# Expert tiles from the first position of the closing step, three halves in two positions, with the last chunk routed inside that step

### What is the reference?

```python
x = x + attention(layernorm(x), ctx, ctx, Wq, Wk, Wv, Wo, valid_lens)
f = layernorm(x).reshape(4096, 128)
expert = argmax(f @ centroids.T, axis=1)
alpha = sigmoid(sum(f * centroids[expert], axis=-1))
h = layernorm(f) * gamma[expert] + beta[expert]
y = f + relu(h @ W1[expert].T + b1[expert]) @ W2[expert].T + b2[expert]
x = x + alpha * y + (1 - alpha) * f
```

### Which lines change?

The tiles' halves begin at position 0 of step 10, three in two positions for the 16 positions of that step and one in each position after it. The two transposes ahead of tile 0 and its first fetch of w1 come at position 15 of step 9; tile 1 is transposed into another bank (`z_bank`). Chunk 7's end is drawn together inside step 10 (features at position 8, their transposes at 9, scores at 10, choice at 10 to 12, places at 13 to 15), and step 11 as a step of its own is gone. The first table is built two positions sooner and names 17 tiles, not 16; the second is built at positions 15, 0 to 3 in five places, not seven. On GpSimd, chunk 5's scatter comes ahead of chunk 6's residual and second normalisation, chunk 6's ahead of chunk 7's, and chunk 7's after 5 stores, not 7. On SyncE, four of the eight padding writes follow the loads of tiles 17 to 20.

```diff
-    NEARLY = 16
+    NEARLY = 17
...
-    STEPS = NCH + 4
+    STEPS = NCH + 3
     FFN_FROM = NCH + 2
-    UP_AT = 4
-    TABLE_AT = 24
-    BEFORE_LAST_SCATTER = 7
-
-    def ffn_tile(k, pos):
-
-        n = POS * (k - FFN_FROM) + pos - UP_AT
-        return (n // 2, n % 2) if 0 <= n < 2 * (NTILE + 1) else (None, None)
+    EARLY_AT = 8
+    LATE_AT = {(NCH + 2, 15): (0,), (NCH + 3, 0): (1, 2), (NCH + 3, 1): (3,), (NCH + 3, 2): (4,), (NCH + 3, 3): (5, 6)}
+    LAST_TAIL = NCH + 2
+
+    def halves_at(k, pos):
+
+        n = POS * (k - FFN_FROM) + pos
+        lo, hi = (3 * n // 2, 3 * (n + 1) // 2) if n < POS else (n + POS // 2, n + POS // 2 + 1)
+        return [(h // 2, h % 2) for h in range(lo, hi) if h < 2 * (NTILE + 1)] if n >= 0 else []
...
+        def z_bank(i):
+
+            return pj_bank if i == 1 else pv_bank[:, i % 2]
...
+            def pad(experts):
+                for e in experts:
+                    row = sp.value_load(pad_place[0:1, e:e + 1], min_val=0, max_val=E * ROOM - P)
+                    sp.dma_start(routed[bass.ds(row, P), :], empty[:, :]).then_inc(s["padded"], 16)
+
             sp.wait_ge(s["pad_ready"], 1)
-            for e in range(E):
-                row = sp.value_load(pad_place[0:1, e:e + 1], min_val=0, max_val=E * ROOM - P)
-                sp.dma_start(routed[bass.ds(row, P), :], empty[:, :]).then_inc(s["padded"], 16)
+            pad(range(4))
             sp.wait_ge(s["scattered_late"], 16 * (B - CB * ROUTED_EARLY))
             sp.wait_ge(s["table_ready"], 2)
             for i in range(NEARLY, NTILE):
+                if i == NEARLY + 4:
+                    pad(range(4, E))
                 if i == SURELY_FULL:
                     sp.wait_ge(s["padded"], 16 * E)
                 load_tile(i)
...
-            for k in range(NCH, NCH + 3):
-                step(k // 2, k % 2)
+            step(NCH // 2, 0)
...
-            for i in range(BEFORE_LAST_SCATTER):
+            route_vars(NCH - 2)
+            pool.wait_ge(s["scattered"], 16 + 16 * CB * (NCH - 3))
+            scatter(NCH - 3, 1)
+            residual(NCH - 2, 0, waited=True)
+            normalise_again(NCH - 2, 0, waited=True)
+            store(0)
+            route_vars(NCH - 1)
+            scatter(NCH - 2, 0)
+            residual(NCH - 1, 1)
+            normalise_again(NCH - 1, 1)
+            for i in range(1, 5):
                 store(i)
-            step(NCH // 2 + 1, 1)
-            for i in range(BEFORE_LAST_SCATTER, NTILE):
+            scatter(NCH - 1, 1)
+            for i in range(5, NTILE):
                 store(i)
...
             def up(i):
                 if i == 0:
                     pe.wait_ge(s["zT_ready"], 2)
+                    pe.wait_ge(s["exp_done"], CREDIT + SLOTS * NCH - 1)
...
             def ffn(k, pos):
-                i, half = ffn_tile(k, pos)
-                if (k, pos) == (FFN_FROM, UP_AT - 1):
+                if (k, pos) == (FFN_FROM - 1, POS - 1):
                     turn_z(0)
                     turn_z(1)
-                if half == 0 and i < NTILE:
...
+                for i, half in halves_at(k, pos):
+                    if half == 0 and i < NTILE:
...
-                    if tail and pos == FT:
+                    if tail and pos == (9 if known and k == LAST_TAIL else FT):
                         pe.wait_ge(s["feats_ready"], k - 2)
...
-                    if tail and pos == 14:
+                    if tail and pos == (10 if known and k == LAST_TAIL else 14):
                         pe.wait_ge(s["fT_ready"], k - 2)
...
+                    if known and (k, pos) == (LAST_TAIL, 13):
+                        ranks(NCH - 1)
-                    if known and (k, pos) == (ROUTED_EARLY + 3, 9):
+                    if known and (k, pos) == (ROUTED_EARLY + 3, EARLY_AT):
                         count_rows(ROUTED_EARLY)
-                    if known and (k, pos) == (STEPS - 1, 7):
+                    if known and (k, pos) == (LAST_TAIL, 15):
                         count_rows(NCH)
-                    if known and k >= FFN_FROM:
+                    if known and k >= FFN_FROM - 1:
                         ffn(k, pos)
...
+                    if known and (k, pos) in ((LAST_TAIL, 11), (LAST_TAIL, 12)):
+                        choose(NCH - 1, 2 * pos - 21)
+                        choose(NCH - 1, 2 * pos - 20)
...
-                    if tail and pos == 7:
+                    if tail and pos == (6 if known and k == LAST_TAIL else 7):
                         row_stats(k - 3, (3,))
                         moments(k - 3)
...
+                    if known and k == LAST_TAIL and pos >= 13:
+                        placing(NCH - 1, (NCH - 1) % 2, pos - 13)
-                    if tail and pos == 10:
+                    if tail and pos == (8 if known and k == LAST_TAIL else 10):
                         normalise_rows(k - 3)
...
-                    if known and k == ROUTED_EARLY + 3 and pos >= 10:
-                        early_table(pos - 10)
-                    if known and k >= FFN_FROM:
-                        if POS * (k - FFN_FROM) + pos in range(TABLE_AT, TABLE_AT + 7):
-                            late_table(POS * (k - FFN_FROM) + pos - TABLE_AT)
+                    if known and k == ROUTED_EARLY + 3 and 0 <= pos - EARLY_AT < 6:
+                        early_table(pos - EARLY_AT)
+                    if known:
+                        tables(k, pos)
+                    if known and k >= FFN_FROM - 1:
                         ffn(k, pos)
```

More of the change, by code:

```diff
@@ L454, in route_vars, with residual @@
                 assert NPL == len(steps)
-            def residual(c, buf):
-                if not (isinstance(c, int) and c == 0):
+            def residual(c, buf, waited=False):
+                if not (isinstance(c, int) and c == 0 or waited):
                     pool.wait_ge(s["scattered"], 16 + 16 * CB * (c - 1))
@@ L461, in residual, with normalise_again @@
                 pool.tensor_tensor(rows[buf][:, :, D:2 * D], feats[:, :, :], x_all[:, bass.ds(CB * c, CB), :], ALU.add).then_inc(s["residual_ready"], 1)
-            def normalise_again(c, buf):
-                if not (isinstance(c, int) and c == 0):
+            def normalise_again(c, buf, waited=False):
+                if not (isinstance(c, int) and c == 0 or waited):
                     pool.wait_ge(s["scattered"], 16 + 16 * CB * (c - 1))
@@ L592, in turned_z @@
                     act.wait_ge(s["up_done1"], i - 3)
-                act.activation(zT[i % 4], pv_bank[:, i % 2, D:2 * D], ACT.Copy).then_inc(s["zT_ready"], 1)
+                act.activation(zT[i % 4], z_bank(i)[:, D:2 * D], ACT.Copy).then_inc(s["zT_ready"], 1)
             def hidden(i, e):
@@ L613, in ffn @@
                     turned_z(1)
-                if half == 0 and i < NTILE:
[L615 to L622, removed]
+                for i, half in halves_at(k, pos):
+                    if half == 0 and i < NTILE:
+                        if i + 1 == NEARLY:
+                            act.wait_ge(s["table_ready"], 2)
+                        if i + 1 < NTILE:
+                            tile_experts[i + 1] = tile_expert_of(i + 1)
+                            fetch_w1(i + 1, tile_experts[i + 1])
+                        hidden(i, tile_experts.pop(i))
+                    if half == 1 and i + 2 < NTILE:
+                        turned_z(i + 2)
             def step(t, r):
@@ L683, in step @@
                         max_rows(k - 2, 1, r)
-                    if pick and pos == 3:
-                        act.wait_ge(s["best_ready"], k - 3)
+                    if pick and pos == 3 or known and (k, pos) == (LAST_TAIL, 12):
+                        act.wait_ge(s["best_ready"], k - 3 + (pos == 12))
                         act.activation(gate_e[:, :, :], best[:, :, :], ACT.Exp, scale=-1.0).then_inc(s["gate_exp"], 1)
-                    if tail and pos == FT:
+                    if tail and pos == (9 if known and k == LAST_TAIL else FT):
                         act.wait_ge(s["fT_done"], k - 2)
@@ L882, in placing @@
                     if not (isinstance(c, int) and c == 0):
-                        dve.wait_ge(s["scattered"], 16 + 16 * CB * (c - 1))
+                        dve.wait_ge(s["scattered"], 16 + 16 * CB * (c if isinstance(c, int) and c == NCH - 2 else c - 1))
                     dve.wait_ge(s["place_step"], 2 * c + 2)
@@ L1000, in ffn, with tables @@
             def ffn(k, pos):
[L1001 to L1012, removed]
+                for i, half in halves_at(k, pos):
+                    if half == 0 and i < NTILE:
+                        if i == 0:
+                            dve.wait_ge(s["table_ready"], 1)
+                            dve.wait_ge(s["b2_in"], 16)
+                        if i == NEARLY:
+                            dve.wait_ge(s["table_ready"], 2)
+                        tile_experts[i] = expert_of(i)
+                        hidden(i, tile_experts[i])
+                    if half == 1 and i >= 1:
```

(50 more changed lines are left out.)

### Where does the old version spend its time?

How to read it: one execution, slowest core, us unless ns; L and a number is a source line. 1 busy time by engine, 2 the same in 40 slices (tenths; PEclk the granted TensorE clock), 3 DMA queues, 4 the chain that set the end, 5 groups by cost and what they waited for, 6 DMA issues and landing times. The chain is left out here.

```text
span 357.5 us, 10043 instructions
## 1 busy us (share of the span) xinstructions
PE 288.7 (81%) x3063; PEld 234.1 (65%) x3063; DVE 254.5 (71%) x797; ACT 207.1 (58%) x516; POOL 156.9 (44%) x182
## 2 busy tenths in 40 slices
PE   1164878698889989989989898986689978999990
PEld 0143668567667767667667576753479967999980
DVE  6569536558788898898898988959447766666650
ACT  0461524477585775866867566566246753777750
POOL 8459601011035146164273470727217776455542
PEclk9995767589999999999999999999569998999996
DMA  5968977535464556565557262010244144544000
GB/s 121 282 217 223 205 246 230 96 125 163 113 210 116 134 184 173 180 165 155 183 135 218 109 168 71 16 59 13 76 113 131 68 166 123 150 129 129 30 10 0
DMA packets 64717, 48.56 MB, mean 136 GB/s; under 512 B 8385, under 2 KB 59886, under 8 KB 64672
## 3 DMA queue, kind: packets, MB, share of 16 engines
q1 hardware_dynamic: 56496, 38.62, 39.1%
q0 software_dynamic: 2832, 6.50, 5.2%
q10 hardware_dynamic: 5344, 2.89, 3.1%
HBM read 27.45 MB, written 21.00 MB: 136 GB/s over the span
## 5 line engine op out<-in xcount | busy, mean ns | idle before, releaser
L1059 DVE TENSOR_REDUCE neg_max<-s_bank 128x4 f32<-128x512 f32 x128 | 86.8, 684 | 17.9 <-PE s_bank L1264 17.1
L637 ACT ACTIVATE e_ring<-st_bank 128x512 f32<-128x512 f32 x128 | 75.2, 598 | 31.7 <-PE st_bank L1254 25.7
L1264 PE MATMUL s_bank<-k_stack,q_stack 97*128 97x128 bf16 x512 | 51.7, 226 | 7.3 <-DMA k_stack<-mask_scr 5.1
L1254 PE MATMUL st_bank<-q_stack,k_stack 100*128 100x256 bf16 x256 | 49.9, 277 | 4.2 <-DMA q_stack<-m_scr 2.7
L1264 PEld LDWEIGHTS s_bank<-k_stack,q_stack 97*128 97x128 bf16 x512 | 40.5, 102 | 13.7 <-DMA k_stack<-mask_scr 5.2
L1177 PE MATMUL pv_bank<-w2T,w_stage 128*128 x312 | 42.6, 280 | 4.0 <-DVE w_stage L982 4.0
L1233 PE MATMUL pv_bank<-e_ring,v_blk 128*32 128x128 f32 x1024 | 42.0, 283 | 0.0
L1177 PEld LDWEIGHTS pv_bank<-w2T,w_stage 128*128 128x128 f32 x312 | 38.3, 193 | 5.3 <-issue 5.2
L982 DVE TENSOR_SCALAR w_stage<-s_bank,b1T 128x128 f32<-128x128 f32 x78 | 23.9, 346 | 24.6 <-issue 14.5
L483 POOL TENSOR_TENSOR q_parts<-q_rest,q_parts 128x512 bf16<-128x512 f32 x8 | 9.3, 1157 | 65.8 <-ACT q_parts L648 65.8
L477 POOL DMA_INDIRECT routed<-rows,place x32 | 31.6, 987 | 13.2 <-issue 7.7
(11 more groups left out here) (201 smaller groups left out, 601.5 us busy)
## 6 DMA issues: line engine op xcount, KB each, us to landing
q_stack<-q_scr SPq DMA_DIRECT2D x32, 192.0 KB
k_stack<-k_scr SPq DMA_DIRECT2D x16, 384.0 KB
q_stack<-routed SPq DMA_DIRECT2D x37, 130.0 KB, 2.1
q_scr<-q_parts SPq DMA_DIRECT2D x8, 384.0 KB, 3.5
k_scr<-k_parts SPq DMA_DIRECT2D x8, 384.0 KB, 2.3
ctx_in<-in_ctx_dram SPq DMA_DIRECT2D x8, 256.0 KB, 2.9
w_stage<-in_L_ffn_W_dram SPq DMA_DIRECT2D x8, 256.0 KB, 5.3
q_scr<-q_parts SPq DMA_DIRECT2D x8, 256.0 KB, 3.5
```

The source lines that it names most:

```text
L637: act.activation(e_ring[:, pos % 4], st_bank[:, pos % 2], ACT.Exp).then_inc(s["exp_done"], 1)
L1059: dve.tensor_reduce(neg_max[:, (pos // 4) % 2, SG * (pos % 4):SG * (pos % 4 + 1)], s_bank[:, pos % 2], AX.X, ALU.max, negate=True).then_in ...
L1254: last = pe.matmul(st_bank[:, pos % 2, 2 * j:2 * j + 2, :], k_stack[r][0:MROWS, 2 * g + j, S * b:S * (b + 1)], q_stack[r][0:MROWS, 2 * g + ...
L1264: last = pe.matmul(s_bank[:, pos % 2, j, :], q_stack[(r + 1) % 2][0:KROWS, pr, j % 2, S * b:S * (b + 1)], k_stack[(r + 1) % 2][0:KROWS, pr ...
```

### How long did it take before?

| before | |
|---|---|
| time, median of 3 runs | 357.04 us (356.75 to 360.54) |
| the profiled execution: its own time, its span | 359.25 us, 357.5 us |
| busy: PE, DVE, ACT, POOL | 288.7, 254.5, 207.1, 156.9 us |
| PE busy and its granted clock, 250 to 255 us | 3.84 us, 0.68 |
| the same, 255 to 260 us | 2.32 us, 0.50 |
| the same, 260 to 265 us | 4.48 us, 0.50 |
| the same, 265 to 270 us | 4.99 us, 0.95 |
| the same, 290 to 300 us | 6.69 us, 0.83 |
| the same, 310 to 320 us | 10.00 us, 1.00 |
| two w1 matmul groups that follow each other on the chain | 303.26 and 305.16 us |

### Did it help?

The kernel now needs 1.0% more time.

The changed kernel took 362.86 us (median of 12 runs, 359.63 to 366.79); beside it the kernel before took 359.05 us (median of 12 as well, 354.57 to 361.42, among them the three runs given above). The ratio is 1.0104, with an interval from 1.0068 to 1.014: slower by 1%, where 353.3 us and a gain of 1% were forecast. Executions of either kernel differ by several microseconds, so the stretch that the change touches is read from the traces.

What follows compares the result with a forecast made beforehand. Limits in turn: the first tile's wait for its rows, VectorE building the second table and that table's load, then TensorE at 1.90 us a tile. 2.5 + 2.9 - 1.7 = 3.7 us, 357.04 to 353.3 us, between 348.8 and 358.5.

Steps and rivals of the forecast that it cites:

- Tiles start 2.5 us earlier: Before the first tile: chunk 5's scatter, put ahead of two POOL operations, lets the first loads start earlier; 2.5 us gained.
- The second table's load gives 2.9 us back: At the second table's first load: an extra early tile hides 1.9 us more, half the padding leaves the queue; 2.9 us gained.
- The end of chunk 7's attention costs 1.7 us among the tiles: Behind the first transposes: work done before during the first load's wait is now paid among the tiles; about 1.7 us lost.
- The way to the other side: Chunk 7's routing, tiles and table crowd VectorE; TensorE waits at features, scores, ranks, table later: 360 us; over 1% slower 0.16.

### Why was the prediction wrong?

**The main cause.** The change is slower by 1.04% (0.68% to 1.4%) because the early start of the tiles, 2.41 us, is paid for with new waits of TensorE: 4.80 us where 0.43 stood, for VectorE at three steps of the last chunks' routing, and 2.08 us where 0.54 stood, for tile loads. Two parts of the change stand out: GpSimd's new order, which stretches the wait for the last chunk's choice of expert to 2.24 us, and padding writes in the middle of the load queue, behind which a tile waited. With those two parts alone put back, chunk 7's residual and second normalisation ahead of chunk 6's scatter and all padding ahead of the loads, the choice was waited for 0.73 us and no late load at all, and the slowdown was gone: a median of 358.55 us beside 361.02 of the kernel before, and a ratio of 0.982 (0.974 to 0.989, from two executions of six against eight), where the changed kernel has 1.010. How much each part weighs is not shown. Put back singly they took 1.5 us off the choice and 1.4 us off the loads in the trace, but the times of these two kernels, 1.0071 (0.9985 to 1.0157) and 1.0025 (0.9907 to 1.0143) of the kernel before, fit with none of the slowdown left as well as with all of it. Nor are they the only way out: with both left as changed, but chunk 7's routing at its old positions and one half of a tile in each position, the choice was waited for 0.17 us and the ratio was 1.0009 (0.9975 to 1.0043).

**Tiles start 2.5 us earlier, since the scatter that they wait for stands ahead of two GpSimd operations: right.** Measured from a matmul that both kernels run ahead of all that was moved (the rank matmul of chunk 5, called the common matmul here), tile 0 started 2.41 us earlier; with the scatter moved alone in the kernel before, 2.33 us.

**The second table's load gives 2.9 us back: wrong, the step that failed most.** TensorE's waits for loads rose by 1.5 us. There was little to get: the load and the issue before it lay on the chain that ended last, but TensorE had matmuls to run meanwhile and stood still for that load only 0.54 us in the kernel before. And the sum counted one more early tile against the time of one load and not what the load queue issues afterwards: after four loads came four padding writes, 1.1 us each, and the next load started 5.7 us after the one before it, at 1.9 us a tile. The table's last operation also started 2.2 us later after the common matmul (59.81 us against 57.61), as eleven tiles, not nine and a half, now stood ahead of the last chunk's count. Where the table came 5.6 us earlier, with one half of a tile in each position, tile 20 came only 1.0 us earlier.

**The end of chunk 7's attention costs 1.7 us among the tiles: mis-sized by what it left out.** The sum put the waits for VectorE at nothing. The matmuls of that end did move among the tiles, but the larger cost lay in TensorE's in-order waits for VectorE: 1.17 us at chunk 6's ranks, 1.39 at chunk 7's features and 2.24 at its choice, 4.80 us where the kernel before had 0.43. The first came in every kernel whose tiles started at position 0 (0.97 to 1.17 us) and in none that started at position 4 (0.17). The second comes with the close order, chunk 7's routing drawn together in step 10: put alone into the kernel before, it raised that wait from 0.26 to 1.39 us. The third needs the close order and GpSimd's order at once. With the close order alone the choice was waited for 0.20 us, and that kernel was as fast as before (0.998, 0.992 to 1.004); with GpSimd's order and the old positions it was 0.17. From tile 0 to tile 20 the changed kernel lost 5.1 us (54.87 us against 49.74), the waits named here and for loads rose by 5.9.

**The way to the other side was named, but not its cause.** The prediction's way to a slower kernel, with a chance of 0.16 for over 1%, was TensorE waiting for VectorE at features, scores and ranks, and a later table. That is what came, but for the scores of chunk 7, at which no wait stood. The prediction put it down to VectorE's work in fewer positions. That is not what the runs show: the waits of one half of a tile in each position were no smaller (5.25 us), and when the choice and the loads were freed, the waits for VectorE in the second table stayed the same (3.75 us against 3.71). It was the order, and GpSimd's hold on VectorE, which the prediction left out although the trace of the kernel before had it: while GpSimd's two operations ran there, from 245.92 us on, two operations of VectorE that take 0.17 us each took 1.20 and 0.97.

**VectorE held by GpSimd.** In the changed kernel a VectorE operation with two inputs from SBUF, 0.35 us elsewhere, lasted 2.12 us while GpSimd's two ran beside it, 1.28 and 1.04 us; with those moved ahead of the scatter the operation in its place took 0.35 us, and TensorE's wait for the choice fell by 1.5 us. The Trainium skill, page "SBUF — State Buffer", section "Who interferes with whom", states that a VectorE instruction with two SBUF inputs contends with a GpSimd instruction that reads SBUF, through a read interface that the two share. By that rule, the trace agrees, 2.12 us against 0.35.

**What stays open.** The trace shows 2.57 us of a measured 3.8 us (362.86 less 359.05, 2.4 to 5.0 by the interval); the traced execution of the changed kernel, 360.38 us, was its second fastest of twelve. The kernel with both parts put back came out faster than its trace says, whose end lies 0.95 us later after the common matmul than that of the kernel before; there the traced execution was the slowest of six. Why the same early start left TensorE 2.63 us at chunk 6's scores in the changed kernel, and 0.52 us there but 4.17 us at the first load with both parts put back, stays open too.

### What carries over to other kernels?

Moving work earlier on one engine moves what stood there to a new time: for each operation that is put off, look which engine it will then run beside, and whether the two slow each other just ahead of a result that an in-order engine waits for; a hold can be read from the trace of before, as an operation that lasts several times as long as its equals. In a queue that issues one transfer at a time (here 1.1 us from one padding write to the next), what stands between two loads counts with its whole issue time, and a place where the queue waits anyway (here for the table) is the better one. How long a load lasts on the chain is not what its hiding gives back; how long the next engine stands still for it is. Where one step feeds the next across engines, count the work between producer and consumer on both, step by step: a sum of TensorE's own matmuls leaves out the waits.

### What did the runs show of the hardware that was not expected?

In the changed kernel GpSimd's two operations, back to back, held one VectorE instruction through both of them: besides the 2.12 us above, an addition of 128 x 8 values, of a kind that took 0.17 us in the kernel before, took 2.93 us. It began during GpSimd's last scatter issue (248.53 to 249.49) and ended behind the second of the two operations, which ran from 249.51 to 251.77. In the kernel before, VectorE came through between the two: the operations below ended at 247.22 and 248.23, GpSimd's at 247.20 and 248.19, and the third, 0.35 us elsewhere, was done at 272.70 beside GpSimd's ends at 272.55 and 273.59. When it does and when not stays open. DVE's timeline, first of the kernel before, then of the changed one:

```profile
246.02 1.20 DVE L903 TENSOR_SCALAR tiles<-tiles 128x8 f32<-128x8 f32 x1
247.26 0.97 DVE L904 TENSOR_SCALAR tiles<-tiles 128x8 f32<-128x8 f32 x1
...
271.88 0.82 DVE L995 SCALAR_TENSOR_TENSOR xn<-oT_raw,q_stack 128x128 f32<-128x128 f32 x1
```

```profile
248.89 2.93 DVE L964 TENSOR_TENSOR group_from<-expert_from,done 128x8 f32<-128x8 f32 x1
```

The clock of TensorE goes with the scatter of the times: of 23 executions of the kernel before in one job, the fastest took 351.21 us at a mean granted clock of 0.946, the slowest 362.62 us at 0.911. In the kernel with both parts put back, TensorE waited 4.17 us for the first load and was busy for only 0.98 us of 250 to 255 us; from 255 to 260 us the granted clock was 0.50, the 1.2 GHz level, and 1.00, the 2.4 GHz level, only from 265 us on (to 300 us). In the changed kernel, where TensorE was busy for 2.72 us of 250 to 255 us, it was 1.00 from 260 us on. In these two executions the longer idle stretch went with the longer time at half clock among the first tiles.
